# An attention block on 8 cores: the bias row added to x by accumulating DMAs instead of GpSimd

**Profiler page.** One profiled execution on the slowest core, in us unless ns is written; L12 is line 12 of the kernel. 1 busy time (PEld: TensorE's weight loads), 2 busy tenths in 40 slices (PEclk: granted clock), 3 DMA queues, 4 the chain that ended last, 5 costly groups with the idle time before them and its releaser, 6 DMA issues. The chain is left out here.

```text
span 294.5 us, 3777 instructions; the slowest of 8 cores (291.7 to 294.5 us)
## 1 busy us (share of the span) xinstructions
PE 284.9 (97%) x1313; PEld 234.8 (80%) x1313; DVE 245.1 (83%) x399; ACT 143.4 (49%) x263; POOL 34.6 (12%) x30
## 2 busy tenths in 40 slices
PE   7999999699999999999999999999999999999994
PEld 5788788588868888878888886888888788888883
DVE  2587667985879998998999999899999989866754
ACT  3485556535518565434555553455455434434320
POOL 1009104910000000000044000003500000000000
PEclk9999999979999999999999999999999999999999
DMA  6978222000000000000330000034000003000004
GB/s 158 282 213 322 96 71 76 0 0 2 0 0 0 2 0 1 0 2 0 144 142 0 3 0 0 0 145 142 1 2 0 1 0 138 8 0 2 0 0 142
DMA packets 5154, 15.44 MB, mean 52 GB/s; under 512 B 784, under 2 KB 1808, under 8 KB 4240
## 3 DMA queue, kind: packets, MB, share of 16 engines
q1 hardware_dynamic: 5136, 15.21, 15.7%
HBM read 11.01 MB, written 4.19 MB: 52 GB/s over the span
## 5 line engine op out<-in xcount | busy, mean ns | idle before, releaser
L781 PE MATMUL o_ps<-v_hi,prob_hi 128*128 128x512 f32 (+1 forms) x172 | 66.5, 387 | 0.0
L782 PE MATMUL o_ps<-v_lo,prob_hi 128*128 128x512 f32 (+1 forms) x172 | 65.3, 383 | 0.0
L418 ACT ACTIVATE prob_hi<-prob 128x512 fp32r<-128x512 f32 x43 | 27.2, 633 | 59.6 <-PE o_ps L787 33.9
L787 PE MATMUL o_ps<-v_hi,prob_lo 128*128 128x512 f32 (+1 forms) x172 | 46.4, 383 | 0.0
L519 DVE TENSOR_TENSOR key_max<-ring,key_max 128x512 f32<-128x512 f32 x56 | 44.0, 786 | 2.6 <-DVE key_max L519 0.5
L361 POOL TENSOR_TENSOR xnat<-xnat,bias_row 128x512 f32<-128x512 f32 x16 | 25.5, 1624 | 153.8 <-DMA xnat<-in_x_dram 136.5
L567 DVE TENSOR_TENSOR prob_lo<-prob,prob_hi 128x512 fp32r<-128x512 f32 x43 | 31.7, 737 | 8.4 <-ACT prob L419 8.4
L781 PEld LDWEIGHTS o_ps<-v_hi,prob_hi 128*128 128x128 f32 x172 | 32.3, 188 | 7.0 <-issue 0.8
L410 ACT COPY ring<-s_ps 128x512 f32<-128x512 f32 x64 | 34.9, 580 | 5.3 <-PE s_ps L756 4.5
L782 PEld LDWEIGHTS o_ps<-v_lo,prob_hi 128*128 128x128 f32 x172 | 32.3, 188 | 6.1
L787 PEld LDWEIGHTS o_ps<-v_hi,prob_lo 128*128 128x128 f32 x172 | 31.7, 188 | 6.0
(11 more groups left out here) (135 smaller groups left out, 448.0 us busy)
## 6 DMA issues: line engine op xcount, KB each, us to landing
xnat<-in_x_dram SPq DMA_DIRECT2D x4, 1024.0 KB, 9.7
out_dram<-xnat SPq DMA_DIRECT2D x3, 1024.0 KB, 4.5
ring<-in_xT_dram SPq DMA_DIRECT2D x5, 512.0 KB, 10.3
xt_in<-in_xT_dram SPq DMA_DIRECT2D x3, 512.0 KB, 10.3
ring<-in_wo_dram SPq DMA_DIRECT2D x4, 256.0 KB, 5.9
ring<-in_wvT_dram SPq DMA_DIRECT2D x3, 256.0 KB, 6.1
out_dram<-xnat SPq DMA_DIRECT2D x3, 256.0 KB, 2.9
ring<-in_wvT_dram SPq DMA_DIRECT2D x2, 128.0 KB, 3.4
```

What stands on the lines that cost most here:

```text
L418: nc.scalar.activation(prob_hi[i][:, :], prob[i][:, :], ACT.Exp).then_inc(s_prob_hi, 1)
L781: nc.tensor.matmul(ps[:, cols], hi, v_hi[:, m, cols], start=m == 0, stop=False)
L782: nc.tensor.matmul(ps[:, cols], hi, v_lo[:, m, cols], start=False, stop=False)
L787: mm = nc.tensor.matmul(ps[:, cols], lo, v_hi[:, m, cols], start=False, stop=m == NT - 1)
```

**Starting point.**

| what | value |
|---|---|
| time, median of 3 runs | 299.17 us (298.42 to 299.72) |
| the profiled execution's own time | 296.33 us |
| span of the slowest core, core 4 | 294.5 us, mean granted clock 0.994 |
| core 1 | 294.3 us, clock 1.000 |
| core 5 | 291.7 us, clock 1.000 |
| cores 0, 3, 6 | 294.4, 294.5, 294.0 us, clock 0.994 each |
| PE (TensorE) busy | 284.9 us, 97% |
| DVE (VectorE) busy | 245.1 us, 83% |
| ACT (ScalarE) busy | 143.4 us, 49% |
| POOL (GpSimd) busy | 34.6 us, 12%; of it 16 additions to xnat, 25.5 us |
| DMA, mean over the span | 52 GB/s |
| PE waits for DVE's xt_lo at `sum_ps`, core 4, core 1 and core 5 | 2.6 us each, once |
| store of one unit (1 MB), issue to landing | 4.5 us |

**Task.**

```python
# x: (8, 32, 64, 512), n = 32*64 = 2048 rows for each image; 512 -> 64 for q and k
q = x @ wq + bq
k = x @ wk + bk
v = x @ wv + bv
attn = softmax(q @ k.T)          # 2048 x 2048 for each image
out = (attn @ v) @ wo + bo
return out + x
```

**Modification.** GpSimd no longer computes the sum. For each unit, once its x has landed, it issues one DMA from `bias_row` (read four times, once for each tile) into the unit's half of `xnat`, which adds instead of overwriting. Each unit has a semaphore of its own, since a DMA's increments can't be told apart by one count; VectorE's `finish` waits for it.

```diff
-        s_xbias = sem("s_xbias")
+        s_xbias = [sem(f"s_xbias{c}") for c in range(NU)]
...
-            def add_bias(u, j):
-
-                if j == 0:
-                    pool.wait_ge(s_x_in[u], 16)
-                nc.gpsimd.tensor_tensor(unit_tile(u, j), unit_tile(u, j), bias_row[:, :],
-                                        ALU.add).then_inc(s_xbias, 1)
-
             for u in range(NU):
-                for j in range(TPU):
-                    add_bias(u, j)
+                pool.wait_ge(s_x_in[u], 16)
+                nc.gpsimd.dma_start(
+                    xnat[:, u % 2 * TPU:(u % 2 + 1) * TPU, :],
+                    bias_row[:, :].rearrange("p (a n) -> p a n", a=1).to_broadcast([P, TPU, D]),
+                    accum_op=ALU.add).then_inc(s_xbias[u], 16)
...
                 if j == 0:
-                    dve.wait_ge(s_xbias, u * TPU + TPU)
+                    dve.wait_ge(s_xbias[u], 16)
                     dve.wait_ge(s_inv, (u + 1) * (P // BK))
```

**Estimate beforehand.** TensorE, busy for 97% of the span, was taken as the bound. The 2.63 us wait plus 1.5 us of clock gave about 4.1 us on some cores, but about 3 overall: 296.1 us, range 294.7 to 298.0.

**Effect.** Run time went down by 1.4%.

The kernel takes 294.39 us (median of four runs) against 299.39 us for the kernel before, run beside it. The ratio is 0.9856, 95% interval 0.9825 to 0.9886, which is 4.3 us less (3.4 to 5.2); the two medians are 5.0 us apart, inside that interval.

A forecast was written before the change was run, and what follows sets the result against it.

The forecast's parts named there:

- the wait: Before 59.09 us TensorE idles 2.63 us for xt_lo; without GpSimd's first eight additions this goes nearly whole.
- the clock: From 58 to 62 us, behind the idle time, the granted clock averages 0.62; avoiding the fall saves about 1.5 us more.
- the DMA: Transfers replacing the additions have time: unit 2's sum is read 40 us after x; even several times 4.5 us is early.
- the sum over the cores: About 4.1 us on a core like core 4, but core 1 kept its clock and becomes slowest: about 3 us.
- the later additions: Additions at 151 to 158 and 203 to 210 us slow VectorE, but TensorE is full there: nothing gained.
- The forecast's way to a slower kernel: A 1 MB accumulating transfer takes over 40 us, unit 2 ends late; at 50 us, about 306 us; chance of slower 0.06.

**Why the prediction was right, and where it was short.**

The kernel became 4.3 us faster (0.9856, interval 0.9825 to 0.9886). The prediction was 3 us, 296.1 us, with a range from 294.7 to 298.0: the direction and the main mechanism were right and the size too small. The median of 294.39 lies 0.3 us under the range; by the ratio, the 299.17 us that it started from become 294.9, just inside it. Of its steps, the wait, the clock and the DMA held; the sum over the cores was mis-sized, and the later additions, put at nothing, cost 0.36 us.

**The cause.** While GpSimd adds, VectorE's operations with two inputs in on-chip SBUF take twice as long or more, and in phase 1 this came through to TensorE. Before, two key_max took 3.00 us and two xt_lo 2.73 under the additions, and TensorE stood idle for 2.63 us until the xt_lo were there; after, they take 1.49 and 1.28, and the idle time is gone. With the DMA for the first two units (0 and 1, whose additions stood in phase 1) alone, the stretch on VectorE from the making of `bias_row`, at about 47 us, to the first write of the first `finish` was 87.65 us, the same as with the whole change; with the DMA for the other two units alone it was 90.5 to 92.2, as before. The kernel's time was 0.9892 (0.9834 to 0.9949) of the time before with the first and 0.9970 (0.9939 to 1.0001) with the second, so about three quarters of the gain is this early part. An operation of VectorE that reads PSUM was not slowed: in the middle of the additions before, v_lo, which reads `o_ps` in PSUM, took 0.69 us right behind a slowed key_max (core 4, VectorE):

```profile
54.06 1.60 DVE L519 TENSOR_TENSOR key_max<-ring,key_max 128x512 f32<-128x512 f32 x1
55.70 0.69 DVE L504 TENSOR_TENSOR v_lo<-o_ps,v_hi 128x512 fp32r<-128x512 f32 x1
```

This is what the Trainium skill says, on the page GPSIMD Engine Reference, section Specifications: GpSimd shares its SBUF interfaces with VectorE and contends with VectorE instructions that have two SBUF inputs. The trace agrees (1.5 us in the mean for a key_max with two SBUF inputs, 0.69 for v_lo).

**The wait of TensorE goes** (forecast: 2.63 us, the two key_max and two xt_lo being 3.0 us shorter; the sum then took the 3 us, though no more than the wait can be gained there). Right, a little more than the wait: the stretch from `bias_row` to the first `finish` became 2.9 us shorter on cores whose clock had not fallen. The busy time of a matmul overlaps the next: the last matmul before the gap started at 56.07 us, the first after it at 59.09, and matmuls of that size, 0.39 us busy each, start 0.23 us apart, so that the gap was 2.8 us. The last 0.1 us isn't accounted for.

**The clock** (forecast: 1.5 us on a core that lost it). Right. With the gap filled by matmuls of no use, all eight cores kept 1.00 there, the upper level (2.4 GHz), and the same stretch was 90.6 us on each, where four cores had had 92.0 to 92.15. The fall comes behind the idle time, not on every core that has it, and costs 1.5 us.

**Which core sets the end** is the step that was mis-sized. The prediction took core 1, which had kept its clock and had a span of 294.3 us, as the slowest core after, and so counted the wait alone, "about 3 us, not 4". Core 1 was near the top in that one execution because its loads and its stores took 1.2 us longer than core 4's (47.83 and 7.24 us, against 47.23 and 6.64). Its head (what lies ahead of `bias_row`) and tail (what lies behind the last `finish`) change from execution to execution, the loss of the clock comes back: in 22 of the 24 later executions of the kernel before that the comparisons use, the slowest core had a mean clock of 0.994 or less (in a 23rd, two cores shared the top, one with 0.991 and one with 0.999). The mean doesn't say where the clock was lost, but with this gap filled or gone it was so in only 5 of 26 executions (leaving out the kernel with eight additions in a row, which lost its clock later). For a core that loses its clock behind the gap the sum is 92.1 - 87.65 = 4.45 us, plus the late part below: 4.8 us; for a core that keeps it, it is 3.3. The measured 4.3 lies between; its interval, 3.4 to 5.2, holds the first and just misses the second. So the term that was mis-sized is the 3 us for the slowest core.

**The later additions** (forecast: nothing, "TensorE is full there"). Missed, by 0.18 us for each of the two units on core 4, 0.36 in all. There the stretches from finish to finish were 52.42 us before and 52.24 after. With the DMA for units 2 and 3 alone they were 52.23 to 52.25 us on every core; with the DMA for units 0 and 1 alone, and so with the later additions kept, 52.40 to 52.62. The additions of unit 2 end at 158 us, and VectorE has not made up the delay 20 us later (from 158 to 176 us it is busy for 17.69 of the 18 us, after the change for 15.67), when the next unit's row maxima pass between VectorE and TensorE. What TensorE's weight loads waited for from 140 to 245 us, before (core 4) and after (core 5):

```profile
PEld max_ps L768 <- DVE xt_hi L541: 1.0, 2, 0.5
...
PEld max_ps L762 <- DVE block_top L528: 0.7, 2, 0.4
...
PEld max_ps L758 <- issue: 0.7, 2, 0.4
PEld max_ps L764 <- issue: 0.7, 2, 0.4
```

The wait for xt_hi has shrunk from 1.0 us to 0.7 of "issue", which is 0.15 us for each of the two units, nearly the whole 0.18. It was 1.0 us or more on every core of every kernel with the later additions, and 0.7 on every core without. That a full stage doesn't make additions free was shown more strongly by moving the first eight into phase 2: in a row the kernel took 1.35% longer than before (TensorE waited 5.2 us and lost its clock); with all sixteen one at a time it kept 2.7 us of gain.

**The accumulating DMA is in time** (forecast: even several times the 4.5 us of a store is early). Right: 8.6 us from issue to landing, issued 39 us ahead of its use. It is also free between `bias_row` and the last `finish`: without any addition or DMA the stretches were the same to 0.01 us. The ratio to before was the same 0.9856 (0.9794 to 0.9918), which leaves open whether the DMAs cost something in the loads ahead or the stores behind. The forecast's way to a slower kernel, 40 us for one transfer, was nowhere near.

**The profiled executions** are only 2.1 us apart (294.5 and 292.4 us of span), and would have supported a smaller gain. Between `bias_row` and the last `finish` core 5 after is 4.7 us quicker than core 4 before; but its head was 1.0 us longer and its tail 1.6. Tails as long came in a kernel without the DMA, too (8.7 us from the last `finish` on, in the one with the additions one at a time), and `bias_row` came at 48.2 to 49.9 us on single cores of two others: most of it is spread. That none of it is a price of the change isn't shown.

**What to carry to other kernels.**

Look at the duration of one and the same VectorE operation with and without GpSimd beside it before asking what GpSimd's share of busy time is: at 12% busy it cost this kernel 1.4%. What it costs depends on where VectorE's delay is handed to TensorE, and on how many such operations stand in a row; moving them to a DMA took the whole cost out of the stretches that were compared, and spacing them out gave more than half of the gain. To size a change on many cores, measure the stretch between two fixed instructions on every core, and ask which kind of core is slowest in most executions, not which was in the one that was profiled.

**What the runs showed of the hardware.**

In a row of additions the two engines keep the same pace: with eight additions moved into phase 2, GpSimd's took 1.69 us each (13.53 for eight), and VectorE's operations beside them started 1.70 us apart, as if the two took turns.

The contention goes both ways. In the kernel with single additions in phase 2, the fourth of unit 0, 1 and 2 fell beside a dense run of VectorE operations, and it was GpSimd that waited (core 5; GpSimd's timeline, then VectorE's in the same time):

```profile
126.68 4.43 POOL L362 TENSOR_TENSOR xnat<-xnat,bias_row 128x512 f32<-128x512 f32 x1 [8.14 <-PE o_ps L788]
...
128.06 0.68 DVE L560 TENSOR_TENSOR prob<-ring,neg_row 128x512 f32<-128x512 f32 x1
128.66 0.68 DVE L568 TENSOR_TENSOR xt_lo<-xt_in,xt_hi 128x512 fp32r<-128x512 f32 x1
129.27 0.68 DVE L582 TENSOR_TENSOR key_sum<-key_sum,xt_in 128x512 f32<-128x512 f32 x1
```

The addition took 4.43 us (4.20 in units 1 and 2) where the other thirteen took 1.30 to 1.96, and VectorE's operations kept their 0.68, but for the last one beside it (0.98). What decides which of the two waits wasn't tried.

An idle gap of TensorE of the same length, 2.6 us, cost the clock on four of eight cores in one execution (the kernel before) and on seven of eight in another (the DMA for units 2 and 3 alone): the mean granted clock from 56 to 64 us was 0.79 or 0.80 on each of them and 1.00 on the rest. None of the cores lost it there once the gap was filled or gone.
